# An LSTM's cell state is written to PSUM for the tanh and again to SBUF for the next step

## The diff under test

The cell is computed twice from the same products: first into the first 16 of the 64 PSUM columns from which this step's gates have been read, then into `gates_sb` for the next step, as before. The cell's tanh reads the PSUM columns. The `cell` semaphore belongs to the first write; a new one, `cell_kept`, belongs to the second, and the next step's products wait for it.

```diff
+        def spent(t):
+
+            slot = (t % BANK_STEPS) * GATES * B
+            return bank[(t // BANK_STEPS) % 2][:, slot:slot + GATES * B]
...
+        cell_kept = sem("cell_kept")
...
                 ac.wait_ge(cell, t + 1)
-                A.activation(tanh_c[:, :], gates_sb[:, nxt, GATES * B:], ACT.Tanh, scale=0.5).then_inc(tanh_done, 1)
+                A.activation(tanh_c[:, :], spent(t)[:, 0:B], ACT.Tanh, scale=0.5).then_inc(tanh_done, 1)
...
                 G = gates_sb
+                if t > 0:
+                    v.wait_ge(cell_kept, t)
                 v.wait_ge(gates_done, t + 1)
                 V.scalar_tensor_tensor(out=prod[:, :], in0=G[:, now, 0:2 * B], scalar=1.0, in1=G[:, now, 3 * B:5 * B],
                                        op0=ALU.add, op1=ALU.mult).then_inc(products, 1)
                 v.wait_ge(products, t + 1)
+                V.scalar_tensor_tensor(out=spent(t)[:, 0:B], in0=prod[:, B:2 * B], scalar=0.5, in1=prod[:, 0:B],
+                                       op0=ALU.mult, op1=ALU.add).then_inc(cell, 1)
                 V.scalar_tensor_tensor(out=G[:, nxt, 4 * B:5 * B], in0=prod[:, B:2 * B], scalar=0.5, in1=prod[:, 0:B],
-                                       op0=ALU.mult, op1=ALU.add).then_inc(cell, 1)
+                                       op0=ALU.mult, op1=ALU.add).then_inc(cell_kept, 1)
                 V.tensor_scalar(o_scaled[:, :], G[:, now, 2 * B:3 * B], 1.0, H_SCALE / 2, ALU.add, ALU.mult).then_inc(o_ready, 1)
```

## The computation

```python
xW = jnp.einsum('ntd,dk->ntk', x, Wx) + b
def step(carry, xw_t):
    prev_h, prev_c = carry
    a = xw_t + prev_h @ Wh
    i = jax.nn.sigmoid(a[:, :Hdim])
    f = jax.nn.sigmoid(a[:, Hdim:2 * Hdim])
    o = jax.nn.sigmoid(a[:, 2 * Hdim:3 * Hdim])
    g = jnp.tanh(a[:, 3 * Hdim:])
    next_c = f * prev_c + i * g
    next_h = o * jnp.tanh(next_c)
    return ((next_h, next_c), next_h)
_, hs = jax.lax.scan(step, (h0, c0), xW_t)
```

## The kernel as it stood

| what | value |
|---|---|
| median of three runs | 346.85 us (346.64 to 348.36) |
| the profiled execution's own time | 346.33 us |
| its span | 344.5 us, 9251 instructions |
| PE busy | 279.1 us, 81% of the span |
| DVE busy | 230.2 us, 67% |
| ACT busy | 179.7 us, 52% |
| POOL busy | 71.9 us, 21% |
| mean granted TensorE clock | 0.785 of full speed |
| chain that ended last | PE 45%, DVE 27%, ACT 15%, issue 6%, POOL 4% |
| its largest lines | L1343 14%, L963 5%, L958 4%, L1846 4%, L1854 4%, L1849 4% |
| prod (L1846), 128 times | 59.9 to 306.2 us |
| tanh of the cell (L963), 128 times | 60.3 to 306.6 us |

### Profiler output for the unedited kernel

One profiled execution on the slowest core, in us unless ns is written; L12 is line 12 of the kernel. 1 busy time (PEld: TensorE's weight loads), 2 busy tenths in 40 slices (PEclk: granted clock), 3 DMA queues, 4 the chain that ended last, 5 costly groups with the idle time before them and its releaser, 6 DMA issues.

```text
span 344.5 us, 9251 instructions
## 1 busy us (share of the span) xinstructions
PE 279.1 (81%) x3510; PEld 173.4 (50%) x3510; DVE 230.2 (67%) x1077; ACT 179.7 (52%) x560; POOL 71.9 (21%) x95
## 2 busy tenths in 40 slices
PE   6949768898998789799988899997787877857243
PEld 2526544785756557576655676654434344321010
DVE  4786885758687777476578667455665564557866
ACT  7424953745467776556545565445225223249670
POOL 2732238700001039300020000001000000005624
PEclk9898987678589975555859656569999999996955
DMA  5500000000000000000000000000000000000003
GB/s 113 165 1 2 4 2 0 3 4 2 2 4 2 2 2 3 0 3 3 2 2 2 3 2 1 2 3 2 0 3 2 1 3 2 0 2 1 0 0 122
DMA packets 3772, 4.04 MB, mean 12 GB/s; under 512 B 1168, under 2 KB 2448, under 8 KB 3728
## 3 DMA queue, kind: packets, MB, share of 16 engines
q1 hardware_dynamic: 3360, 3.28, 3.5%
q10 hardware_dynamic: 368, 0.16, 0.2%
HBM read 2.40 MB, written 1.05 MB: 10 GB/s over the span
## 4 chain that ended last, share of the span: by engine, by line
PE 45%; DVE 27%; ACT 15%; issue 6%; POOL 4%; DMA 1%; ACTq 0%; DVEq 0%; POOLq 0%
PE bank L1343 14%; ACT tanh_c L963 5%; ACT gates_sb L958 4%; DVE prod L1846 4%; PE bank L1407 4%; DVE h_hi L1854 4%; DVE gates_sb L1849 4%; POOL qk_r L529 4%; PE bank L1245 3%; PE bank L1164 3%; PE bank L1252 3%; DVE neg_max L1632 3%; PE bank L1110 2%; PE bank L1187 2%; PE bank L1199 2%
## 5 line engine op out<-in xcount | busy, mean ns | idle before, releaser
L958 ACT ACTIVATE gates_sb<-bank 128x64 f32<-128x64 f32 x128 | 28.6, 224 | 73.8 <-PE bank L1343 71.6
L1343 PEld LDWEIGHTS bank<-h_hi,wh_hi 128*128 128x128 f16 x508 | 25.1, 103 | 72.4 <-DVE h_hi L1854 65.4
L1407 PE MATMUL bank<-ident_b,zero_w 128*128 128x512 bf16 x171 | 55.4, 421 | 0.0
L1846 DVE SCALAR_TENSOR_TENSOR prod<-gates_sb 128x32 f32<-128x32 f32 x128 | 24.6, 192 | 45.7 <-ACT gates_sb L958 43.1
L1343 PE MATMUL bank<-h_hi,wh_hi 128*128 128x16 f16 x508 | 34.2, 177 | 25.5 <-DVE h_hi L1854 24.4
L963 ACT ACTIVATE tanh_c<-gates_sb 128x16 f32<-128x16 f32 x128 | 27.6, 216 | 40.3 <-DVE gates_sb L1849 37.4
L1854 DVE TENSOR_TENSOR h_hi<-o_scaled,tanh_c 128x16 f16<-128x16 f32 x128 | 22.4, 175 | 25.4 <-ACT tanh_c L963 25.3
L1343 PE MATMUL bank<-h_lo,wh_hi 128*128 128x16 f16 x508 | 32.8, 174 | 0.1
L759 ACT ACTIVATE probs<-bank,gain_max 128x512 f32<-128x512 f32 (+1 forms) x44 | 29.4, 676 | 6.5 <-PE bank L1119 6.0
L1245 PE MATMUL bank<-x1T,wx_sb 128*128 128x128 f32 x128 | 31.9, 364 | 0.0
L1343 PE MATMUL bank<-h_hi,wh_lo 128*128 128x16 f16 x508 | 31.5, 171 | 0.0
(11 more groups left out here) (245 smaller groups left out, 516.8 us busy)
## 6 DMA issues: line engine op xcount, KB each, us to landing
xT_sb<-xT SPq DMA_DIRECT2D x4, 256.0 KB, 4.8
outT<-probs SPq DMA_DIRECT2D x4, 256.0 KB, 2.8
wh_sb<-Wh SPq DMA_DIRECT2D x1, 256.0 KB, 2.9
wx_sb<-Wx SPq DMA_DIRECT2D x1, 256.0 KB, 5.1
ffn_nat<-w_down SPq DMA_DIRECT2D x1, 176.0 KB, 3.4
ffn_nat<-w_gate SPq DMA_DIRECT2D x1, 128.0 KB, 3.6
ffn_nat<-w_up SPq DMA_DIRECT2D x1, 128.0 KB, 3.2
w_nat<-w_qkv ACTq DMA_DIRECT2D x1, 64.0 KB, 2.0
```

The source lines that it names most:

```text
L958: A.activation(gates_sb[:, now, 0:GATES * B], bank[(t // BANK_STEPS) % 2][:, slot:slot + GATES * B], ACT.Tanh, scale=scale).then_inc(gates ...
L1343: ins = E.matmul(bank[dst][:, col:col + B], w[:, g * P:(g + 1) * P], h[:, part, :], start=False, stop=True, skip_group_check=True)
L1407: E.matmul(bank[1 - ((t + 1) // BANK_STEPS) % 2][:, :], zero_w[:, :], ident_b[:, :].unsqueeze(1).broadcast_to([P, 4, P]), start=False, sto ...
L1846: V.scalar_tensor_tensor(out=prod[:, :], in0=G[:, now, 0:2 * B], scalar=1.0, in1=G[:, now, 3 * B:5 * B], op0=ALU.add, op1=ALU.mult).then_i ...
```

## Forecast, written ahead of the run

The prediction took a serial loop through PE, ACT and DVE, about 1.76 us per quiet step, as the bound. A tanh 35 ns shorter over 80 to 95 steps saves 2.8 to 3.3 us: 343.8 us expected, between 341.2 and 347.6.

## Timing with the edit

Change in run time: +2.4%.

The changed kernel took 355.97 us (median of 10 runs, 352.06 to 357.78) against 347.5 us for the kernel before (10 runs, 343.28 to 351.79). The ratio is 1.0242, with a 95% interval from 1.0184 to 1.03: slower by some 8.5 us. Single executions of one kernel spread over 6 to 9 us, and the comparison leaves disturbed ones out, so a ratio need not equal the quotient of two medians.

A forecast was written before the change was run, and what follows sets the result against it.

The forecast's parts named there:

- The wait for the kept cell is long fulfilled when it comes.: Before the next step's products on DVE: the new wait is met long before it is reached; no cost was put on it.
- The tanh reads PSUM, 35 ns less.: Cell's tanh on ACT: reading PSUM makes it about 181 ns instead of 216, 2.8 to 3.3 us over 80 to 95 steps.
- The PSUM write costs VectorE no more.: Cell's write on DVE: put at no change, from a PSUM-reading operation of 143 ns against 168 to 175 in SBUF.
- The slot of the second write stays hidden, with 70 ns to spare.: DVE after the cell: o_scaled ends 350 ns after it, h_hi starts at 425 ns, so the added slot costs nothing.
- The forecast's strongest way to a slower kernel: DVE's PSUM write takes or blocks 60 ns or more longer, delaying o_scaled; about 349.5 us; slower overall given 0.16.

## Review

### Why the prediction was wrong

**The main cause.** The forecast was 343.8 us, a faster kernel; the changed kernel took 356.0 us against 347.5, ratio 1.0242. The extra wait ahead of the products made it slower. It never blocks, but as it stands first in the program it leaves the wait for the gates, which blocks in every step, to a VectorE instruction of its own, and the products start 0.09 us after the gates' end instead of 0.02. A fulfilled wait put there alone, in the kernel before, took it from 346.5 to 355.8 us; with the two waits in the other order the changed kernel took 346.7 us instead of 356.0.

**"The wait for the kept cell is long fulfilled when it comes."** This step failed: the forecast put the new wait at no cost, as it is fulfilled long before. It is, but what counts is not whether the new wait blocks but what it does to the one that does. Quiet steps (in which no other work holds up the loop) went from 1.76 to 1.82 us; put the other way round, the same two waits left a quiet step at 1.76 us.

**The tanh reads PSUM, 35 ns less.** Right, and nearly in size: 216 ns became 184 ns, where a pair of 128x64 operations (246 ns from SBUF, 211 ns from PSUM) had let 181 be expected. The Trainium skill, VectorE: DVE Perf Modes, The TRN2 errata, gives ScalarE 52 cycles less from PSUM than from SBUF, at its 1.2 GHz an estimate of 43 ns; the measured 32 ns decides here.

**The PSUM write costs VectorE no more.** Off by 8 ns: 183 ns against 175. The forecast had taken it from one operation that reads PSUM, which says nothing of a write. The forecast's strongest way to a slower kernel, a write that takes or blocks 60 ns longer, had the right sign of the result and the wrong place. It named about 349.5 us, and the measured 356.0 lies above that and above the range of 341.2 to 347.6.

**The slot of the second write stays hidden, with 70 ns to spare.** This failed too, at a smaller size. The forecast let h_hi, the high half of the hidden state, start as soon as the tanh is done and o_scaled, the scaled output gate, has ended. But h_hi has two waits as well; the one for o_scaled stands second, and by the same order it is the instruction of its own, which must come through early enough. In the changed kernel o_scaled ends at 259.81, the tanh at 259.86, so the margin is 50 ns, less than the 70 ns by which the products came later behind a separate wait. h_hi starts at 259.92: 0.04 us of the chain's issue time instead of 0.02. With the waits in the other order and o_scaled ahead of the second write, the gap was 0.02 us and the quiet step 1.74 us; with the waits in the other order alone it was 1.76 us. So the shorter tanh gained nothing in the changed kernel: some 10 ns went to the PSUM write and some 20 ns to this wait.

**How 65 ns a step become 8.5 us.** The loss of a quiet step, 60 to 65 ns, times 128 would be 7.7 to 8.3 us, but VectorE's and ScalarE's part of the step sets the time in some of the steps only: the chain of the changed kernel holds the separate wait for the gates in 56, which makes 4 us at 70 ns. Between the first and last start of the products the profiled execution grew by 9.1 us (246.3 to 255.4). The 63 of these 127 steps that are quiet in both traces (at most 1.80 us before, 1.86 after) hold 4.0 us of it. Another 5.3 us lie in 14 steps that were quiet before and no longer are, and the other 50 steps together changed by -0.2 us. With the wait alone in the kernel before the three parts are 4.6 us (63 steps), 5.4 us (14) and -1.8 us (50).

At least some of those 14 are steps in which slower TensorE work holds up the loop. The same two matmuls of the side work, before and after:

```profile
240.62 1.10 PE L1236 MATMUL bank<-ynT,twT 128*128 128x512 f32 x2
```

```profile
247.20 2.05 PE L1242 MATMUL bank<-ynT,twT 128*128 128x512 f32 x2 [0.16 <-ACT ynT L795]
```

The granted clock during them was 1.00 before and 0.50 after, the upper and the lower of its two levels (2.4 and 1.2 GHz). In the changed kernel h_hi of that step ends at 248.25 us and its first matmul comes at 249.04, and the step takes 2.51 us instead of 1.76. In the whole profile TensorE's share of the chain rose from 45% to 51%, and its busy time from 279.1 to 292.5 us for the same 3510 matmuls. Of the stretches of 30 us, the one from 180 to 210 us shows the largest fall of the clock (columns: sum, then busy us and count of PE, PE's loads, DVE, ACT and POOL, granted clock, DMA share, GB/s), first before, then after:

```profile
180.00:210.00 30.00, 27.28 (x427) 19.40 (x425) 21.78 (x111) 15.94 (x52) 1.05 (x4) 0.73 0.01 2
```

```profile
180.00:210.00 30.00, 29.18 (x355) 19.80 (x352) 22.29 (x121) 14.76 (x51) 1.57 (x6) 0.51 0.01 2
```

TensorE gets 355 matmuls done there in a longer busy time instead of 427. Not every stretch goes this way: from 120 to 150 us the clock was 0.57 before and 0.66 after. From 60 to 300 us it was 0.77 before, 0.72 after and 0.74 with the wait alone, and 0.79 and 0.75 in the two kernels with the waits in the other order. Over the executions with a recorded clock the mean was 0.776 to 0.801 in the kernel before, 0.735 to 0.768 in the changed one and 0.757 to 0.774 with the wait alone; in the two with the waits in the other order it was 0.761 to 0.805, which overlaps with both. So a lower clock mostly goes with the wait.

It is not the whole loss. Executions with nearly equal mean clocks differ as well: 353.8 us at 0.768 in the changed kernel against 346.1 to 347.9 us at 0.771 to 0.774 with its waits in the other order, and 355.3 us at 0.774 with the wait alone against 345.4 to 348.6 us at 0.776 to 0.779 in the kernel before. Why a loop longer by 65 ns gets less clock, and how much of the 8.5 us the clock makes, no run separated.

**Not settled.** Besides the share of the clock: whether the change, with the blocking wait first and o_scaled ahead of the second write, is faster than the kernel before: its quiet step is 20 ns shorter, but its ratio of 0.9982 has an interval that holds 1 (0.9925 to 1.0039).

### What to carry to other kernels

In a serial loop, look at how many waits stand ahead of each instruction of the loop, and put the one that really blocks first in the program, so that the instruction carries it. In these kernels a further wait became an instruction of its own; it left the quiet step at 1.76 us where it was fulfilled early, and it cost 70 ns a step where it was the last to come. A new semaphore "that has long come" is to be priced by what it displaces. Where an operation is shortened, check the other input of its reader, which may now arrive last.

### What the runs showed of the hardware that was not expected

- VectorE starts an instruction 0.02 us after the end of the ScalarE operation that its own wait is for, and 0.09 us after it where the wait is a separate instruction (from the gates' tanh to the products, in the chains of all five kernels).
- The order of two waits in the program decides which of them is separate: the same two waits gave 356.0 us in one order and 346.7 us in the other.
- VectorE writes 128x16 fp32 into PSUM in 183 ns and into SBUF in 175 ns, and ScalarE's tanh of 128x16 takes 184 ns from PSUM and 216 ns from SBUF.
- The two kernels with the blocking wait as a separate instruction had mean granted TensorE clocks of 0.735 to 0.774 over their executions, the kernel before 0.776 to 0.801. One pair of side matmuls took 1.10 us at a granted clock of 1.00 and 2.05 us at 0.50.
